# Scores of the explicit layers: the row tile of h made stationary, the weighted rows of both sides moving

## What was changed

A score group now has a 128-row tile of h as its stationary operand and the weighted rows `mhi`/`mlo` as the moving one. For each row tile there are two groups, UA and UB, of 256 and 384 columns (tiles 0 and 1) or 384 and 256 (tiles 2 and 3). One of the five 128-column blocks of a row tile is extra because the diagonal block is needed from both sides. UA of tile 0 and UB of tile 3 hold the diagonal block of both sides: their moving operand is two runs of 128 columns, one of each side. W_left and W_right are handed over untransposed. All six `mhi`/`mlo` are waited for before UA of tile 0. VectorE has three products for every tile; before, tile 0 had two.

```diff
-            return [("V", b, l, 0)] + [(k, b, l, t) for t in range(NT) for k in ("UL", "UR")]
+            return [("V", b, l, 0)] + [(k, b, l, t) for t in range(NT) for k in ("UA", "UB")]
...
+    def group_width(kind, t):
+        first = [2, 2, 3, 3][t]
+        return (first if kind == "UA" else NT + 1 - first) * P
+
+    def group_of(m, kind, t, c):
+        both = m.rearrange("p (side c) s -> p side c s", side=2)
+        if (kind, t) == ("UA", 0) or (kind, t) == ("UB", NT - 1):
+            return both[:, :, c, t * P:(t + 1) * P]
+        if kind == "UA":
+            return both[:, 0, c, 0:group_width(kind, t)]
+        return both[:, 1, c, S - group_width(kind, t):S]
...
-                    if kind in ("UL", "UR"):
-
-                        side = int(kind == "UR")
-                        if i == 0:
-
-                            pe.wait_ge(mhi_done.sem, mhi_done.at(it, (b, l, (side + 1) * NC - 1)))
-                            pe.wait_ge(mlo_done.sem, mlo_done.at(it, (b, l, (side + 1) * NC - 1)))
+                    if kind in ("UA", "UB"):
+
+                        if kind == "UA" and i == 0:
+
+                            pe.wait_ge(mhi_done.sem, mhi_done.at(it, (b, l, 2 * NC - 1)))
+                            pe.wait_ge(mlo_done.sem, mlo_done.at(it, (b, l, 2 * NC - 1)))
                         cols = slice(i * P, (i + 1) * P)
-                        to = slice(0, max((i + 1) * P, MIN_COLS)) if side == 0 else slice(min(i * P, S - MIN_COLS), S)
                         dst = open_bank(job, it, last)
-                        split_product(dst[:, to], [(mhi[:, side * NC + c, cols], mlo[:, side * NC + c, cols],
-                                                    hthi[b][:, c, to], htlo[b][:, c, to])
-                                                   for c in range(NC)]).then_inc(full[kind].sem, 1)
+                        split_product(dst[:, 0:group_width(kind, i)],
+                                      [(hthi[b][:, c, cols], htlo[b][:, c, cols], group_of(mhi, kind, i, c), group_of(mlo, kind, i, c))
+                                       for c in range(NC)]).then_inc(full[kind].sem, 1)
...
-                        if t > 0:
-                            dve.tensor_tensor(e[:, t, 0:lo], source_of("UL", b, l, t)[:, 0:lo], adjt[b][:, t, 0:lo], ALU.mult)
-
-                        dve.tensor_tensor(lower[:, t, :], source_of("UL", b, l, t)[:, lo:lo + P], upper[:, t, :],
-                                          ALU.mult).then_inc(left_done.sem, 1)
-                        dve.wait_ge(full["UR"].sem, full["UR"].at(it, (b, l, t)))
-                        dve.tensor_tensor(e[:, t, lo:S], source_of("UR", b, l, t)[:, lo:S], adjs[b][:, t, lo:S],
-                                          ALU.mult).then_inc(right_done.sem, 1)
+                        ua, ub = (source_of(k, b, l, t) for k in ("UA", "UB"))
+                        if t == 0:
+
+                            dve.tensor_tensor(e[:, t, 0:P], ua[:, P:2 * P], adjs[b][:, t, 0:P], ALU.mult)
+                            dve.tensor_tensor(lower[:, t, :], ua[:, 0:P], upper[:, t, :], ALU.mult).then_inc(left_done.sem, 1)
+                            dve.wait_ge(full["UB"].sem, full["UB"].at(it, (b, l, t)))
+                            dve.tensor_tensor(e[:, t, P:S], ub[:, 0:S - P], adjs[b][:, t, P:S], ALU.mult).then_inc(right_done.sem, 1)
...
+                        else:
+
+                            dve.tensor_tensor(e[:, t, 0:lo], ua[:, 0:lo], adjt[b][:, t, 0:lo], ALU.mult).then_inc(left_done.sem, 1)
+                            dve.wait_ge(full["UB"].sem, full["UB"].at(it, (b, l, t)))
+                            dve.tensor_tensor(lower[:, t, :], ub[:, 0:P], upper[:, t, :], ALU.mult)
+                            dve.tensor_tensor(e[:, t, lo:S], ub[:, P:2 * P], adjs[b][:, t, lo:S], ALU.mult).then_inc(right_done.sem, 1)
...
-        give(name, a.transpose(0, 2, 1) if a.ndim == 3 else a)
+        give(name, a.transpose(0, 2, 1) if a.ndim == 3 and name not in ("L1_gnn_W_left", "L1_gnn_W_right") else a)
```

More of the change, by code:

```diff
@@ L206, in program @@
                           {"T": NC, "U": 1}.get(k, 0))
-                for k in ("T", "U", "M", "V", "HS", "D", "C", "UL", "UR")}
+                for k in ("T", "U", "M", "V", "HS", "D", "C", "UA", "UB")}
         row1_done = signal("row1_done", keys("E", SOFT, 1), 1, 1)
@@ L274, in program @@
         empties = {"T": relu_done, "U": exp_done, "M": mlo_done, "V": biased_done, "HS": hs_done,
-                   "D": dlo_done, "UL": left_done, "UR": right_done}
+                   "D": dlo_done, "UA": left_done, "UB": right_done}
         def w_turn(it, l):
@@ L404, in open_bank @@
                     s = empties[k] if k != "C" else ctx_done if l in SOFT else ectx_done
-                    if not (k == "M" and job[0] in ("UL", "UR")):
+                    if not (k == "M" and job[0] in ("UA", "UB")):
                         pe.wait_ge(s.sem, s.at(it - turn, (b, l, i)))
@@ L794, in run @@
                         lo = t * P
-                        dve.wait_ge(full["UL"].sem, full["UL"].at(it, (b, l, t)))
+                        dve.wait_ge(full["UA"].sem, full["UA"].at(it, (b, l, t)))
                         if t == 0:
                             dve.wait_ge(ahi_done.sem, ahi_done.at(it, (b, l, 0), 1))
-                        if t > 0:
-                            dve.tensor_tensor(e[:, t, 0:lo], source_of("UL", b, l, t)[:, 0:lo], adjt[b][:, t, 0:lo], ALU.mult)
-                        dve.tensor_tensor(lower[:, t, :], source_of("UL", b, l, t)[:, lo:lo + P], upper[:, t, :],
-                                          ALU.mult).then_inc(left_done.sem, 1)
@@ L804, in run @@
-                        dve.wait_ge(full["UR"].sem, full["UR"].at(it, (b, l, t)))
-                        dve.tensor_tensor(e[:, t, lo:S], source_of("UR", b, l, t)[:, lo:S], adjs[b][:, t, lo:S],
-                                          ALU.mult).then_inc(right_done.sem, 1)
+                        ua, ub = (source_of(k, b, l, t) for k in ("UA", "UB"))
[4 more added lines that the diff above has]
+                            dve.tensor_tensor(e[:, t, P:S], ub[:, 0:S - P], adjs[b][:, t, P:S], ALU.mult).then_inc(right_done.sem, 1)
+                        elif t < NT - 1:
+                            dve.tensor_tensor(e[:, t, 0:lo], ua[:, 0:lo], adjt[b][:, t, 0:lo], ALU.mult)
+                            dve.tensor_tensor(lower[:, t, :], ua[:, lo:lo + P], upper[:, t, :], ALU.mult).then_inc(left_done.sem, 1)
+                            dve.wait_ge(full["UB"].sem, full["UB"].at(it, (b, l, t)))
+                            off = group_width("UB", t) - (S - lo)
+                            dve.tensor_tensor(e[:, t, lo:S], ub[:, off:off + S - lo], adjs[b][:, t, lo:S], ALU.mult).then_inc(right_done.sem, 1)
+                        else:
+                            dve.tensor_tensor(e[:, t, 0:lo], ua[:, 0:lo], adjt[b][:, t, 0:lo], ALU.mult).then_inc(left_done.sem, 1)
+                            dve.wait_ge(full["UB"].sem, full["UB"].at(it, (b, l, t)))
+                            dve.tensor_tensor(lower[:, t, :], ub[:, 0:P], upper[:, t, :], ALU.mult)
+                            dve.tensor_tensor(e[:, t, lo:S], ub[:, P:2 * P], adjs[b][:, t, lo:S], ALU.mult).then_inc(right_done.sem, 1)
```

## The computation

```python
adj_tri = jnp.triu(adj, k=1)
diag_mask = jnp.triu(adj, k=0) - adj_tri
for l in range(L):                                        # L = 2
    m_left = jnp.einsum('bsh,oh->bso', h, W_left[l])
    m_right = jnp.einsum('bsh,oh->bso', h, W_right[l])
    u_left = jnp.einsum('bih,bjh->bij', h, m_left) / temper
    u_right = jnp.einsum('bih,bjh->bij', h, m_right) / temper
    u = u_left * adj_tri + u_left * diag_mask + u_right * jnp.swapaxes(adj_tri, 1, 2)
    delta_exp_u = jnp.exp(u) * adj
    attention = delta_exp_u / (jnp.sum(delta_exp_u, axis=2, keepdims=True) + 1e-10)
    h_lin = jnp.einsum('bsh,oh->bso', h, W_lin[l]) + b_lin[l]
    ctx = jnp.matmul(attention, h_lin)
    h = jax.nn.relu(_layer_norm(ctx, ln_a[l], ln_b[l]))
```

## The kernel as it stood

| what | before |
|---|---|
| time, median of 3 | 2728.29 us (2728.08 to 2732.36) |
| time of each execution | 2732.36, 2728.08, 2728.29 us |
| span of the profiled execution | 2731.4 us |
| TensorE (PE) busy | 2595.0 us, 95% |
| VectorE (DVE) busy | 1950.0 us, 71% |
| GpSimd (POOL) busy | 1505.6 us, 55% |
| ScalarE (ACT) busy | 1179.4 us, 43% |
| granted TensorE clock, mean | 0.988 |
| chain that ended last, TensorE's share | 69% |

### Its profile

How to read it: one execution, slowest core, us unless ns; L and a number is a source line. 1 busy time by engine, 2 the same in 40 slices (tenths; PEclk the granted TensorE clock), 3 DMA queues, 4 the chain that set the end, 5 groups by cost and what they waited for, 6 DMA issues and landing times.

```text
span 2731.4 us, 44232 instructions
## 1 busy us (share of the span) xinstructions
PE 2595.0 (95%) x14816; PEld 2432.2 (89%) x14816; DVE 1950.0 (71%) x4484; ACT 1179.4 (43%) x2116; POOL 1505.6 (55%) x1485
## 2 busy tenths in 40 slices
PE   7999989999899998999989999899998999999997
PEld 7989889899798998989989899898998989999896
DVE  5785767857678577785677856778577785787756
ACT  3434444344444444344434444344443344443443
POOL 4565455654556544565545655556554565545645
PEclk9999999999999999999999999999999999999999
DMA  4110221101211012110121101211012110120111
GB/s 152 36 32 17 71 97 36 36 22 63 96 36 36 30 63 88 36 36 30 63 88 36 36 30 64 88 36 35 30 64 88 36 35 30 63 94 28 35 30 32
DMA packets 88585, 140.03 MB, mean 51 GB/s; under 512 B 4848, under 2 KB 71920, under 8 KB 88304
## 3 DMA queue, kind: packets, MB, share of 16 engines
q1 hardware_dynamic: 88304, 136.60, 15.4%
HBM read 124.00 MB, written 12.58 MB: 50 GB/s over the span
## 4 chain that ended last, share of the span: by engine, by line
PE 69%; DVE 17%; issue 6%; ACT 4%; POOL 3%; DVEq 0%; ACTq 0%; POOLq 0%
PE bank L419 65%; DVE n L888 2%; DVE x L893 2%; PE bank L461 2%; DVE e L777 2%; DVE biased L691 1%; DVE vlo L765 1%; PE bank L520 1%; ACT n L673 1%; DVE stats L710 1%; DVE rmax L724 1%; DVE n L893 1%; ACT whi L566 1%; POOL linlo L918 1%; DVE stats L859 1%
## 5 line engine op out<-in xcount | busy, mean ns | idle before, releaser
L419 PE MATMUL bank<-whi,hThi 128*128 128x384 f32 x1536 | 528.1, 344 | 40.2 <-ACT e L588 27.4
L419 PE MATMUL bank<-whi,hTlo 128*128 128x384 f32 x1536 | 522.8, 340 | 0.0
L419 PE MATMUL bank<-wlo,hThi 128*128 128x384 f32 x1536 | 522.8, 340 | 0.0
L918 POOL TENSOR_TENSOR vlo<-biased,vhi 128x384 fp32r<-128x384 f32 x256 | 263.7, 1030 | 290.4 <-ACT vhi L571 290.4
L937 POOL TENSOR_TENSOR hTlo<-hTf,hThi 128x512 fp32r<-128x512 f32 x192 | 251.7, 1320 | 208.5 <-DVE hThi L757 208.5
L419 PEld LDWEIGHTS bank<-whi,hThi 128*128 128x128 f32 x1536 | 294.0, 191 | 47.8 <-ACT e L588 32.1
L419 PEld LDWEIGHTS bank<-wlo,hThi 128*128 128x128 f32 x1536 | 294.4, 192 | 1.5
L419 PEld LDWEIGHTS bank<-whi,hTlo 128*128 128x128 f32 x1536 | 293.8, 191 | 0.0
L419 PE MATMUL bank<-hThi,vhi 128*128 128x256 f32 (+2 forms) x768 | 252.8, 329 | 27.7 <-issue 19.3
L974 POOL TENSOR_TENSOR e<-e,lower 128x128 f32<-128x128 f32 x128 | 93.5, 730 | 318.0 <-DVE e L805 318.0
L913 POOL TENSOR_TENSOR wlo<-wraw,whi 128x1152 fp32r<-128x1152 f32 x99 | 261.9, 2675 | 7.2 <-ACT whi L566 7.2
(11 more groups left out here) (111 smaller groups left out, 6610.5 us busy)
## 6 DMA issues: line engine op xcount, KB each, us to landing
adj<-in_adj_dram SPq DMA_DIRECT2D x16, 1024.0 KB, 8.0
adjT<-in_adj_t_dram SPq DMA_DIRECT2D x16, 1024.0 KB, 10.2
x<-in_x_dram SPq DMA_DIRECT2D x32, 384.0 KB, 4.5
out_dram<-n SPq DMA_DIRECT2D x32, 384.0 KB, 3.2
wraw<-in_L_gnn_Wl_dram SPq DMA_DIRECT2D x17, 576.0 KB, 3.9
wraw<-in_L_gnn_Wr_dram SPq DMA_DIRECT2D x17, 576.0 KB, 4.1
wraw<-in_L_gnn_Ws_dram SPq DMA_DIRECT2D x17, 576.0 KB, 4.5
wraw<-in_L_gnn_W_left_dram SPq DMA_DIRECT2D x16, 576.0 KB, 4.9
```

The source lines that it names most:

```text
L419: ins = pe.matmul(dst, a, c, start=(k == 0), stop=(k == total - 1))
L918: pool.tensor_tensor(dst, biased[:, biased_done.index[(b, l, i)] % RING, :], hi.bitcast(F32), ALU.subtract).then_inc(vlo_done.sem, 1)
```

## Expected

The prediction took TensorE, busy 95% of the span, as the bound. Of 32 us saved by columns half is lost to the wait, leaving 16 x (1.0 - 0.1), about 14 to 16 us: 2713 us, range 2707 to 2723.

## On the chip

The edit hardly moved the run time (+0.31%).

The changed kernel is slower: 2740.11 us (median of 6 runs, 2736.21 to 2740.36) against 2730.55 us before (6 runs, 2728.08 to 2732.83); ratio 1.0031, 95% interval [1.0021, 1.0041]. The profiled execution took 2740.25 us, its span is 2738.5 us, 7.1 us more than before. Its mean granted clock is 0.981 (0.977 to 0.982 over the six executions), against 0.988 before.

What follows compares the result with a forecast made beforehand.

Steps and rivals of the forecast that it cites:

- The columns: Explicit score stage: 9 x 256 columns fewer per graph and layer make it 1.0 us shorter, 32 us over 32 graph-layers.
- The longer wait eats half of it: First score group waits for all six weighted rows: nothing gained in half the graph-layers, at most about 0.1 us lost elsewhere.
- The clock behind the wait: Score matmuls: 256 columns cost about 0.11 us in every stage; no lower clock after a wait was priced.
- The additional VectorE product, off the path: VectorE's extra product in the score stage: a few tenths of a us, not on the path.
- The strongest way to end slower: 18 of 72 score matmuls, moving two separate 128-column runs, stream at half rate: 69 us more, about 2782 us; slower 0.06.

## Review

### Why the prediction was wrong

The prediction said 2713 us, 0.6% faster; the kernel got 0.31% slower, 2740.1 against 2730.6 us. The main cause is TensorE's clock. A stage here is the score work of one graph in one explicit layer, eight groups of matmuls; there are 32. With all six weighted rows waited for at once, TensorE stands idle 2.4 to 3.7 us ahead of the first score group in 16 of them, and 13 of these 16 then run their first groups at half clock, which costs 21.1 us, against 6.0 us in 4 stages before. With only that idle time filled by repeated products, whose results are thrown away, the kernel took 2721.5 us, 0.37% less than before, with no stage at half clock.

- **The columns, right.** 2304 columns less per stage were priced at 1.0 us. At full clock and with no wait a stage's score groups went from 11.55 to 10.60 us, which is 0.95 x 32 = 30.4 us.
- **The longer wait eats half of it, right but for a few us.** Forecast was that in 16 of 32 stages nothing is left, as the old left group was work done while waiting, and that the other 16 wait 0.1 us at most; 14 to 16 us should remain. Measured: the idle time ahead of the first group grew by 30.7 us (22.0 to 52.7); the 8.4 us between the first two groups fell away, and with it some 5 us that the second start had cost (16 x 0.31). By these terms alone the stages would be 30.4 + 8.4 + 5 - 30.7 = 13 us shorter; in the other 16 stages the new wait is 0.06 us.
- **The clock behind the wait, wrong: this is the step that failed.** The prediction read "256 columns cost about 0.11 us" from starts 0.12 and 0.23 us apart and used it for every stage, as if a longer idle time changed only when the work starts. In the changed kernel the granted clock went from 1.00 to 0.50 behind a wait of 3.70 us, 256-column matmuls lay 0.22 us apart, and a stage took 12.15 us instead of 10.60. The difference to before is 21.1 - 6.0 = 15 us, and -13 + 15 = +2 us is what the stages show (461.0 to 463.2). It could have been seen: the rows that were read came from a pair at full clock, but half of the same stages in the kernel before took 14 us instead of 12.4, at a clock of 0.50. The Trainium skill ("TensorE: Matmul & The Clock Gate", section "What's actually happening") says that a gate lets through part of the clock's pulses and that how busy TensorE was of late decides; the trace agrees, with 1.00 and 0.50 and nothing lasting between. Its section "HAM oscillation — how this bites in real kernels" describes a wait that makes the work behind it begin at the lower clock, and that this is paid at every wait; 13 of 16 stages here agree.
- **The additional VectorE product, off the path: not quite.** 4.9 us of the 7.1 us by which the span grew were lost outside the score stages, nearly all as more idle time of TensorE there (113.4 us against 108.7). In layer 3, graph 1, the last value tile's low part was ready 8.15 us after the last score group instead of 7.63, and the attention product waited for such low parts 2.9 us in all, against 0.4. That this comes of VectorE, which has as much to do in a shorter stage, was not tested, and where the remaining 2.4 us come from was not isolated. With the wait filled the time outside the stages was 8.7 us more than in the kernel before, and with row tile 0 cut as in the kernel before 8.6 us more, but there TensorE idled only 1.4 and 0.9 us more: it was busy some 7 us longer over the same instructions, and more of that time lay at a granted clock of 0.50 (at most 26.4 and 25.6 us can be put down to it there, against 19.6 in the kernel before and in the changed one). How much of this growth is the clock's stays open.
- **The strongest way to end slower, wrong.** It was that a moving operand of two separate runs streams at half the rate. At full clock its matmuls start 0.12 us apart, like those of one run of 256 columns. The old kernel with nothing but the longer wait was slower by 1.1% (2761.8 against 2731.6 us), and the new operands with the old waits (row tile 0 cut as in the kernel before) were faster by 0.27% (2725.5 us).

With the clock held behind the waits the gain is about 10 us (2721.5 against 2731.6 us), less than the 14 to 16 forecast: the stages give 18.7 us, of which 6.0 are the half clock that four stages of the kernel before had and the other 13 or so what the columns save less what the longer waits cost. The growth outside the stages takes 8.7 us back.

### What to carry to other kernels

Before two short groups with separate waits are merged into one that waits for all, look at what the engine did while it waited: here 1.07 us of useful work split the wait in two, and without it the clock fell in 13 of 16 stages instead of 4. Price a longer TensorE wait with the work behind it at the lower clock, 1.6 us a time here, and read the granted clock of every repetition of a stage in the trace before, not of one. Where a wait can't be shortened, work put into it can pay for itself: 24 repeated products saved 18.6 us.

### What the runs showed that was not expected

The clock fell behind fairly short waits, and not every time. Behind 3.7 us of idleness it fell in 16 of 16 stages (eight of the changed kernel, eight of the kernel before with only the longer wait). Behind 2.3 to 2.5 us it fell in 5 of 8 and in 2 of 8 of the same two kernels. Behind 1.9 us followed, after 1.07 us of work, by another 0.5 us it fell in 4 of 8 (the kernel before) and in 3 of 8 (the new operands with row tile 0 cut as before). With the wait filled, so that at most 0.9 us was left idle, it fell in none of 16. What decides in the middle cases was not isolated. The fall also comes late: the windows show a clock of 1.00 while the engine idled, and in the kernel before with only the longer wait the first matmuls after it still started 0.12 us apart, for about half a microsecond, before the rest slowed to some 0.22.

The clock fell outside the score stages too, and what it cost there differs from place to place. In a soft layer, transposes of the third pair ran at full clock in the kernel before (the first two lines: start, duration, instruction) and partly at half clock with the wait filled (the last two, a timeline line and a window):

```profile
849.18 1.52 PE L461 MATMUL bank<-ident,n 128*128 128x128 f32 x12
851.83 0.41 PE L419 MATMUL bank<-vhi,attThi 128*128 128x384 f32 x1 [1.12 <-DVE attTlo L840]
```

```profile
845.23 2.77 PE L475 MATMUL bank<-ident,n 128*128 128x128 f32 x12
844.00:846.00 2.00, 1.63 (x8) 0.61 0.00 0
```

The twelve transposes took 2.77 us instead of 1.52, but the wait of 1.12 us for VectorE behind them was gone, so that here the lower clock cost next to nothing. In a score stage at half clock it cost 1.6 us. The times scatter with the clock as well: of 18 executions of the kernel before, the slowest, 2740.43 us, had the lowest mean granted clock, 0.982, where the others had 0.986 to 0.994.
